# Graph-attention and FFN kernel: FFN weight groups run for two graphs at a time, over all eight groups twice, with the layers' pieces moved and the weights' sums of squares on ScalarE

**Profile.** How to read it: one execution, slowest core, us unless ns; L and a number is a source line. 1 busy time by engine, 2 the same in 40 slices (tenths; PEclk the granted TensorE clock), 3 DMA queues, 4 the chain that set the end, 5 groups by cost and what they waited for, 6 DMA issues and landing times.

```text
span 825.8 us, 9543 instructions
## 1 busy us (share of the span) xinstructions
PE 668.0 (81%) x3280; PEld 553.3 (67%) x3280; DVE 548.3 (66%) x1091; ACT 336.8 (41%) x566; POOL 162.6 (20%) x139
## 2 busy tenths in 40 slices
PE   0005778968997699969599697798989999999994
PEld 0004667746786578847598587686868888787994
DVE  8877797979976886787369846445452524345673
ACT  4535454554653264334344425161321505041561
POOL 0336132474605700611330000200000000001000
PEclk9999998979999899998799899899999999999998
DMA  8933077476289637989995606751331405052750
GB/s 269 313 131 115 30 243 264 166 158 162 102 288 262 151 128 282 250 234 369 372 232 198 230 1 210 274 154 52 102 102 49 135 23 175 25 158 98 229 180 29
DMA packets 94088, 143.38 MB, mean 174 GB/s; under 512 B 7634, under 2 KB 67154, under 8 KB 94036
## 3 DMA queue, kind: packets, MB, share of 16 engines
q1 hardware_dynamic: 84308, 115.44, 41.5%
q0 software_dynamic: 9728, 27.30, 14.4%
HBM read 115.42 MB, written 27.30 MB: 173 GB/s over the span
## 4 chain that ended last, share of the span: by engine, by line
PE 45%; DVE 27%; issue 12%; DMA 7%; ACT 4%; POOL 3%; SPq 0%; POOLq 0%; DVEq 0%; ACTq 0%
PE ps L746 17%; PE ps L728 15%; PE ps L1000 7%; DVE bn L245 3%; DVE ps L247 3%; PE ps L951 3%; DVE top_at L1039 3%; DVE top L1038 2%; DMA layer_rows<-y 2%; POOL x L233 2%; DVE diag L321 1%; DVE hT_lo L981 1%; ACT exp L964 1%; PE ps L300 1%; DMA fx<-layer_rows,token 1%
## 5 line engine op out<-in xcount | busy, mean ns | idle before, releaser
L746 PE MATMUL ps<-fxT_hi,fw_hi 128*128 128x512 f32 (+2 forms) x352 | 122.0, 347 | 3.5 <-DVE fxT_lo L570 2.5
L746 PE MATMUL ps<-fxT_hi,fw_lo 128*128 128x512 f32 (+2 forms) x352 | 121.4, 345 | 0.0
L746 PE MATMUL ps<-fxT_lo,fw_hi 128*128 128x512 f32 (+2 forms) x352 | 121.3, 345 | 0.0
L728 PE MATMUL ps<-fw_hi,hid_hi 128*128 128x512 f32 x256 | 105.1, 411 | 17.2 <-DVE fx L654 13.8
L1000 PE MATMUL ps<-w_hi,hT_hi 128*128 128x512 f32 x256 | 106.9, 417 | 0.0
L728 PE MATMUL ps<-fw_hi,hid_lo 128*128 128x512 f32 x256 | 103.6, 405 | 0.0
L728 PE MATMUL ps<-fw_lo,hid_hi 128*128 128x512 f32 x256 | 102.9, 402 | 0.0
L1000 PE MATMUL ps<-w_lo,hT_hi 128*128 128x512 f32 x256 | 102.8, 402 | 0.0
L1000 PE MATMUL ps<-w_hi,hT_lo 128*128 128x512 f32 x256 | 102.4, 400 | 0.0
L692 ACT ACTIVATE fw_hi<-fw 128x1024 fp32r<-128x1024 f32 x44 | 46.1, 1049 | 135.5 <-PE ps L728 135.5
L654 DVE TENSOR_TENSOR fx<-fx,ps 128x512 f32<-128x512 f32 x56 | 38.1, 686 | 79.5 <-PE ps L728 79.2
(11 more groups left out here) (225 smaller groups left out, 1297.6 us busy)
## 6 DMA issues: line engine op xcount, KB each, us to landing
fw<-in_L_ffn_W_dram SPq DMA_DIRECT2D x88, 512.0 KB, 4.6
xa<-in_x_dram SPq DMA_DIRECT2D x32, 512.0 KB, 4.8
x<-in_x_dram SPq DMA_DIRECT2D x8, 2048.0 KB, 11.7
out_dram<-x SPq DMA_DIRECT2D x32, 512.0 KB, 5.3
layer_rows<-y SPq DMA_DIRECT2D x16, 512.0 KB, 4.5
x<-in_L_xattn_W_dram SPq DMA_DIRECT2D x8, 512.0 KB, 7.3
cs<-in_ctx_dram SPq DMA_DIRECT2D x16, 256.0 KB, 3.6
y<-in_L_xattn_W_dram SPq DMA_DIRECT2D x2, 512.0 KB, 7.7
```

The source lines that it names most:

```text
L728: ins = e.matmul(ps[:, 2 + r % 2], hids[w][:, j, b * P:(b + 1) * P], w2s[x][:, j, h * HALF:(h + 1) * HALF], start=(j == 0 and n == 0), sto ...
L746: ins = e.matmul(ps[:, j % 2, at], w1s[w][:, j % 2, kk], fxT[x][:, kk, at], start=(kk == 0 and i == 0), stop=(kk == KD - 1 and i == 2))
```

**Starting point.**

| what | value |
|---|---|
| median of 3 runs | 833.08 us (832.43 to 836.71) |
| profiled execution | 827.65 us, span 825.8 us |
| PE busy | 668.0 us (81%), 3280 matmuls |
| DVE busy | 548.3 us (66%) |
| ACT busy | 336.8 us (41%) |
| POOL busy | 162.6 us (20%) |
| HBM read, written | 115.42 MB, 27.30 MB |
| chain that ended last | PE 45%, DVE 27%, issue 12%, DMA 7%, ACT 4%, POOL 3% |
| granted TensorE clock, mean | 0.95 of full speed |

**Computes.**

```python
def gat_layer(x, adj, W, a_self, a_neigh, b):        # 8 heads, 128 outputs each
    feat = jnp.einsum('nf,hfo->hno', x, W)
    attn_self = jnp.einsum('hno,ho->hn', feat, a_self)
    attn_neigh = jnp.einsum('hno,ho->hn', feat, a_neigh)
    e = jax.nn.leaky_relu(attn_self[:, :, None] + attn_neigh[:, None, :], 0.2)
    e = e + -1.0e10 * (1.0 - adj)[None]
    out = jnp.einsum('hnm,hmo->hno', jax.nn.softmax(e, axis=-1), feat) + b[:, None, :]
    return jax.nn.elu(jnp.transpose(out, (1, 0, 2)).reshape(out.shape[1], -1))

def ffn(x, Wr, br, W1, b1, W2, b2):                  # W1 1024 x 4096, W2 4096 x 1024
    logits = (x @ Wr + br)[..., 0]
    weights, idx = jax.lax.top_k(logits, 128)        # 128 of 1024 tokens per graph
    perm = jnp.argsort(idx, axis=1)
    tokens = jnp.take_along_axis(idx, perm, axis=1)
    fx = jnp.take_along_axis(x, tokens[..., None], axis=1)
    h = jax.nn.gelu(fx @ W1 + b1, approximate=False)
    rw = jnp.take_along_axis(jax.nn.softmax(weights, axis=1), perm, axis=1)
    return x.at[bidx, tokens].add(rw[..., None] * (h @ W2 + b2))

# x: 4 x 1024 x 1024; ctx: 4 x 1024 x 256; adj = layernorm(x); all float32
x = x + gat_layer(gat_layer(ctx, adj, W0, ...), adj, W1, ...)   # per graph
x = x + ffn(layernorm(x), ...)
```

**Change tried.** The FFN takes graphs 0 and 1 through all eight groups (passes 0 to 7), then graphs 2 and 3 through all eight (passes 8 to 15), always 256 columns in the up-projection and four blocks in the down-projection; every weight is loaded and split twice. The FFN starts once graphs 0 and 1 are turned; graph 2's turning goes into pass 0, and graph 3's additions, norms, ranks and tokens are spread over passes 1 to 7. In the layers, the sums of squares of the weights go from VectorE to ScalarE, layer 1 of the first slot waits for each split weight tile in its turn, and listing, turning, placing, argmax, gathers of rows and sums of squares of the context stand at other places.

```diff
-EARLY = 3
+FIRST = 2
-    PASSES = NGRP + EARLY
+    PASSES = 2 * NGRP
     def early(p):
-        return isinstance(p, int) and p < EARLY
-
-    def late(p):
-        return isinstance(p, int) and p >= NGRP
+        return isinstance(p, int) and p < NGRP
 
     def graphs_of(p):
-        return range(0, B - 1) if early(p) else range(B - 1, B) if late(p) else range(B)
+        return range(0, FIRST) if early(p) else range(FIRST, B)
...
     def downs(p):
...
+        return p * (2 * FIRST)
 
     def chunk_of(p, j):
-        return (p - NGRP if late(p) else p) * FG + j
+        return p * FG + j if early(p) else p * FG + (j - NF)
...
+    def passes(e, turn):
+
+        for p in range(NGRP + 2):
             turn(p)
-        with e.Fori(unrolled, NGRP - 1) as p:
+        with e.Fori(NGRP + 2, PASSES - 1) as p:
             turn(p)
-        for p in range(NGRP - 1, PASSES):
-            turn(p)
+        turn(PASSES - 1)
...
     def pe(e, beside=None):
...
-            full = isinstance(p, int) and p == EARLY
+            full = isinstance(p, int) and p == NGRP - 1
...
-                if full and j == 0:
+                if isinstance(p, int) and p == NGRP and j == 0:
                     e.wait_ge(fx_lo, 2 * B)
...
-        e.wait_ge(fx_lo, 2 * (B - 1))
-        passes(e, turn, EARLY + 2)
+        e.wait_ge(fx_lo, 2 * FIRST)
+        passes(e, turn)
...
         def pe_layer1(e, b, S, between=None):
...
-                if kk == KD // 2 and between:
-                    between(e)
+                if between:
+                    between(e, kk)
+                if n == 0:
+                    e.wait_ge(w1_lo, kk + 1)
...
-        def dve_bound_weights(e, i):
+        def act_bound_weights(e, i):
...
-            done(e.tensor_tensor_reduce(out=junk, in0=part, in1=part, scale=1.0, scalar=0.0, op0=ALU.mult,
-                                        op1=ALU.add, accum_out=bounds[:, col:col + 1]))
+            if i:
+                e.wait_ge(weights_squared, i)
+            e.activation(junk, part, ACT.Square, accum_out=bounds[:, col:col + 1]).then_inc(weights_squared, 1)
...
-                    if b < 2:
-                        sp_square(e, b * SLOTS + S)
+                    if b in (1, 2):
+                        sp_square(e, (b - 1) * SLOTS + S)
...
-                s.pool_x1(e, b)
+                s.pool_x1(e, b, range(NT // 2))
+                if next_weights:
+                    e.wait_ge(next_weights, 32)
+                elif b + 2 < B:
+                    pool_rows(e, b + 2)
+                s.pool_x1(e, b, range(NT // 2, NT))
...
-            s.dve_consts(e)
-            for c in range(4, KD - 1):
-                w1_low(c)
+            w1_low(4)
             dve_turned(e, 0)
             for c in range(KD):
+                if c == KD - 1:
+                    dve_turned(e, 1)
                 dve_layer0(e, 0, c)
...
-                    else:
-                        for i in range(KI + H):
-                            if (2, 3, 3, 4, 4, 4, 4, 5, 6, 7)[i] == S:
-                                dve_bound_weights(e, i)
...
             f.dve_turned(e, 0)
             f.dve_turned(e, 1)
-            f.dve_sum(e, 2)
-            f.dve_turned(e, 2)
+
+            TILES_AT = {(1, FG): 0, (1, FG + 1): 1, (1, FG + 2): 2, (2, 2): 3, (2, FG): 4, (2, FG + 1): 5,
+                        (2, FG + 2): 6, (3, 2): 7}
+            LAST_RANKS_AT = {(4, FG + 3): 0, (5, 2): 1, (5, 3): 2, (5, FG): 3, (5, FG + 1): 4, (5, FG + 2): 5,
+                             (6, 2): 6, (6, 3): 7}
 
             def beside(e, p, at):
...
+                if (p, at) == (0, FG):
+                    f.dve_sum(e, 2)
+                if (p, at) == (0, FG + 3):
+                    f.dve_turned(e, 2)
+                if (p, at) in TILES_AT:
+                    s.dve_tile(e, B - 1, TILES_AT[p, at])
+                if (p, at) == (3, FG):
+                    s.dve_norm(e, B - 1, 0)
+                if (p, at) == (4, FG):
+                    s.dve_norm(e, B - 1, 1)
+                if (p, at) in LAST_RANKS_AT:
+                    s.dve_rank(e, B - 1, LAST_RANKS_AT[p, at])
...
-                if p == EARLY and at == 3:
+                if (p, at) == (8, 3):
                     dve_bounds(e)
-                if p == EARLY and at == FG + 1:
+                if (p, at) == (8, FG + 1):
                     dve_bound_sums(e)
-                if p == EARLY + 1 and at == FG:
+                if (p, at) == (9, FG):
                     dve_verdict(e)
...
                     act_layer1(e, b, S)
-                    if 1 <= b * SLOTS + S <= B * NT // 2:
-                        act_square(e, b * SLOTS + S - 1)
+                    if not b:
+                        for i in range(KI + H):
+                            if (0, 0, 1, 1, 2, 3, 4, 5, 6, 6)[i] == S:
+                                act_bound_weights(e, i)
+                    if SLOTS < b * SLOTS + S <= SLOTS + B * NT // 2:
+                        act_square(e, (b - 1) * SLOTS + S - 1)
```

More of the change, by code:

```diff
@@ L225, in make_ending, with pool_x1 @@
     s.sp_x = sp_x
-    def pool_x1(e, b):
+    def pool_x1(e, b, tiles=range(NT)):
         rows, first = rows_of(b)
-        for t in range(NT):
+        for t in tiles:
             if t % (NT // 2) == 0:
@@ L467, in turn @@
                 beside(e, p)
-        passes(e, turn, EARLY + 1)
+        passes(e, turn)
     f.sp = sp
@@ L546, in turned_bank @@
     def turned_bank(q):
-        return (0, 1, 5, 6, 2, 3, 5, 6)[q]
+        return q if q < 2 else 5 + q % 2
     def pe_turned(e, b):
         e.wait_ge(fx_made, b + 1)
+        if b >= 2:
+            e.wait_ge(fx_lo, 2 * b)
         for q in (2 * b, 2 * b + 1):
@@ L642, in turn @@
             for r, (b, h) in enumerate(blocks_of(p)):
-                if first and r in (3, 4):
-                    w1_low(e, FG + r - 3, r - 3, False)
+                if first and r >= 2:
+                    w1_low(e, FG + r - 2, r - 2, False)
                 e.wait_ge(down_made, downs(p) + r + 1)
                 part = acc[:, b, h * HALF:(h + 1) * HALF]
-                if isinstance(p, int) and p == (EARLY if b == B - 1 else 0):
-                    if r == 0 or b == B - 1:
+                if isinstance(p, int) and p in (0, NGRP):
+                    if r == 0:
                         e.wait_ge(bias_in, 16)
-                        e.wait_ge(fx_turned, 2 * (b + 1) if b == B - 1 else 2 * (B - 1))
+                        e.wait_ge(fx_turned, 2 * FIRST if first else 2 * B)
                     e.tensor_tensor(part, b2[:, h * HALF:(h + 1) * HALF], ps[:, 2 + r % 2], ALU.add).then_inc(added, 1)
@@ L654, in turn @@
                     e.tensor_tensor(part, part, ps[:, 2 + r % 2], ALU.add).then_inc(added, 1)
-                if h and isinstance(p, int) and p == (PASSES - 1 if b == B - 1 else NGRP - 1):
+                if h and isinstance(p, int) and p in (NGRP - 1, PASSES - 1):
                     e.wait_ge(added, downs(p) + r + 1)
@@ L700, in turn @@
                 e.activation(hids[0][:, j, at], hid[:, j % 2, at], ACT.Copy).then_inc(hid_hi, 1)
-                if isinstance(p, int) and p == EARLY and j == 2:
+                if isinstance(p, int) and p == NGRP - 1 and j == 2:
                     e.wait_ge(wl_soft, 1)
@@ L1190, in pool_rows, with pool_places @@
                                      ).then_inc(cx_in, 16)
+        def pool_places(e, b):
             e.wait_ge(table_out, (b + 1) * 16)
@@ L1215, in dve_bounds @@
             e.wait_ge(att_in, 64)
+            e.wait_ge(weights_squared, KI + H)
             dve_bound_rest(e)
@@ L1355, in sync @@
             e.wait_ge(l1_made, B * SLOTS)
-            f.sp_first_down(e, (0, 1))
+            f.sp_first_down(e, (0,))
             sp_rows(e, B - 1, CT - 1)
+            f.sp_first_down(e, (1,))
+            f.sp_bias_down(e)
             f.sp_first_down(e, (2, 3))
-            s.sp_x(e, B - 1, halves=(1,))
-            f.sp_bias_down(e)
             e.wait_ge(argmax_out, B * 16)
@@ L1365, in beside @@
             def beside(e, p):
-                if p == EARLY - 1:
-                    for t in range(NT):
+                if p == 1:
+                    s.sp_x(e, B - 1, halves=(1,))
+                if p in (6, 7):
+                    for t in range((p - 6) * NT // 2, (p - 5) * NT // 2):
                         s.sp_base(e, B - 1, t)
@@ L1380, in gpsimd @@
             pool_rows(e, 0)
+            pool_places(e, 0)
             pool_twice(e, 1)
@@ L1384, in gpsimd @@
                     x1(b - 1)
+                if b == 0:
+                    pool_rows(e, 1)
                 if b + 1 < B:
-                    pool_rows(e, b + 1)
+                    pool_places(e, b + 1)
                 if b + 2 < B:
@@ L1396, in gpsimd @@
             e.wait_ge(f.w2_in[FG - 1], 16)
-            x1(B - 1)
+            x1(B - 1, f.w1_in[FG - 1])
             f.pool_tokens(e, B - 1)
@@ L1457, in vector @@
                     dve_low0(e, 0, c - 1)
-                if c == 2:
```

(85 more changed lines are left out.)

28 lines of the change are left out of this document (4 added, 24 removed).

**Effect.** The kernel now needs 5.3% less time.

| what | before | after |
|---|---|---|
| median | 834.85 us (4 runs, 832.43 to 836.71) | 790.72 us (4 runs, 788.01 to 793.91) |
| ratio, 95% interval | | 0.9474 (0.9427 to 0.9522) |
| profiled execution, span | 827.65 us, 825.8 us | 790.71 us, 788.8 us |
| PE busy, matmuls | 668.0 us (81%), 3280 | 657.6 us (83%), 3760 |
| DVE busy | 548.3 us (66%) | 580.1 us (74%) |

The medians lie 44.1 us apart, the two spans 37.0 us: the profiled execution of the kernel before (827.65 us, mean granted clock 0.950) was 7 us under its own median, that of the kernel after was at its median. Of 20 other executions of the kernel before, timed beside the experiments, the shortest (828.58 us) had a mean granted clock of 0.950 too and the longest (837.65 us) 0.937, so the missing 7 us go with a lower clock. The traces account for the 37.0 us.

The account below looks back on a forecast made before the run. The prediction took TensorE to bound the kernel from 405.41 us, with gaps where VectorE serves graph 3. FFN 14 us less, start about 11 earlier, layers some 10: 35 us off 833 gave 798 us, range 775 to 822.

Parts of the forecast that it names:

- The start without graph 2: At the FFN's start: not waiting for graph 2's gathered rows lets the FFN begin about 11 us earlier.
- Twice the passes for "nearly nothing" on TensorE: In the FFN: 16 new passes at 22.8 us take 365 us, the eleven old ones without stalls about 370 us.
- 28 us of stalls in the old first three passes: Old passes 0 to 2: 129 us held some 28 us of stalls, from graph 3's pieces packed into three passes.
- 1.2 us a pass for chunks that outrun the splitting: In FFN passes: a 24-matmul chunk lasts 2.9 us, the two splits behind it 2.4 us; 19 us added in all.
- The 12 us for norms, bounds and verdict: In the new FFN: an allowance of 12 us added to the passes for norms, bounds and verdict.
- the FFN's gain of 14: New FFN: 365 + 19 + 12 + 10 for the end = 406 us, 14 less than the old 420 us.
- the strongest counter-case: In the FFN: splitting cannot keep pace with chunks and twice-read weights; passes take 26.5 us, total 840 us; slower given 0.05.
- the sum of 420 us for the old FFN: Old FFN: 129 us for passes 0 to 2, 226 for 3 to 7, 65 for graph 3's passes and last scatter.
- The layers, said to gain 10 us by squares taken off VectorE: In the layers, where VectorE is the usual releaser: eleven microseconds of squares taken off it gain some 10 us.

**Why the prediction was right, and where its steps missed.**

**The main cause.** The kernel became 44 us faster by the medians (834.85 to 790.72 us), 37.0 us by the two profiled spans, and the largest part of it is the FFN's new schedule: put alone on the old layers it took 801.6 us, three quarters of the gain. By the two traces the 37.0 us are three parts. The FFN from its first up matmul to its last down block went from 409.6 to 391.4 us (18.2): by unheld times 7.1 us because no up-projection is 128 columns wide any more, 11.0 us because TensorE lost less time to waits and a lower clock (39.2 us before, 28.2 after). The gap between the last layer matmul and the first up matmul went from 14.1 to 3.9 us (10.2). The layers ended at 382.6 instead of 391.3 us (8.7). The stretch behind the last block took 10.8 us in both.

**The start without graph 2, said to bring about 11 us: right.** Before, the last layer matmul ended at 391.3 us, and TensorE waited for graph 2's gathered rows to be normalized and turned, with 8.72 us idle at a stretch, until the FFN began at 405.4; the change cut this gap by 10.2 us. With that wait put back in the kernel after, TensorE idled 8.28 us, the FFN started 10.4 us later and the span grew by 8.0 us. The FFN itself was 2.6 us shorter there, mainly because the first down weight, asked for as the layers end, lands in that gap instead of holding the first up-projection (16.6 us in the kernel after, 14.5 with the wait put back, 11.5 unheld).

**Twice the passes for "nearly nothing" on TensorE: right, and it rests on the width.** The prediction had 370 us for the old eleven passes without stalls and 365 for the new sixteen. With unheld spacings (those of matmuls that nothing holds) they come to 370.3 and 363.2 us, although 480 more matmuls run. The old kernel spent 96 matmuls of each part on 128 columns, in 32 us of up-projection, and these start 0.111 us apart where 256 columns start 0.12 apart. Grouping three graphs and then one (384 and 128 columns), with the same sixteen passes, weights and sum of columns and graph 2 turned ahead of the FFN, took 830.8 us, against 798.6 for the same kernel grouped two and two. The FFN grew by 33.7 us; the unheld up-projections alone differ by 34.8. The Trainium skill, "TensorE: Matmul & The Clock Gate", section "LDWEIGHTS (loading the stationary operand)", gives the time of a weight load as its columns / 1.2, which makes an estimate of 107 ns for 128 weight columns. The 111 ns spacing at 128 columns, only 9 ns under that at 256, agrees with a floor of that size, but no run here changed the weight load alone. The Trainium skill, "TensorE: Matmul & The Clock Gate", section "Back-to-back issue gap", gives about 81 ns at 128 columns and 131 ns at 512 as sustained spacing; here the rows show 111 and 227 ns, and the measurement decides.

**28 us of stalls in the old first three passes: right; that they would nearly vanish: wrong in size.** They took 128.9 us, 28.5 over their unheld sum. The longest wait, in the third pass, stood behind an addition of VectorE:

```profile
518.37 0.79 PE L728 MATMUL ps<-fw_hi,hid_hi 128*128 128x512 f32 x1 [6.42 <-DVE fx L654]
```

The new passes 0 to 7 still lose 19.6 us, of which 5 are new (the first down weight, and the clock behind that wait) and most of the rest stands beside graph 3's norms, ranks and choice at the block boundaries: the down-projections of passes 3, 4 and 6 took 13.4, 13.5 and 15.9 us instead of 11.2. That packing is what costs was shown the other way: the same pieces pushed into passes 1 to 4 made the kernel 17 us slower than the 790.7 us (808.0 us), with pass 2 at 40.8 us, VectorE's tiles standing between the splits that TensorE waits for. The passes that hold the checks on bounds lost about the same in both kernels (10.5 us in passes 3 to 7 before, 8.6 in passes 8 to 15 after).

**1.2 us a pass for chunks that outrun the splitting: wrong.** The prediction added 19 us because a chunk of 24 matmuls takes 2.9 us and the two splits behind it 2.4; but 2.4 fits into 2.9, and the term had no other reason. Passes 10 to 15, which carry no pieces of graph 3 and no bounds, took 22.7 us each (22.9 the last), 11.5 and 11.2, the unheld sum. The 12 us for norms, bounds and verdict were too few by 16 (28.2 us lost in all). That the two errors nearly cancelled is luck: 31 us of losses were forecast and 28.2 measured, so the FFN's gain of 14 came out as 18.2. Since the splitting kept pace, the strongest counter-case, passes of 26.5 us and 840 us in all, did not come either.

**One row misread.** The prediction let passes 3 to 7 end at 760.5 us and take 226; the row at 760.50 is an addition of VectorE inside pass 7, and the passes ended at 765.9 and took 231.5. The 5 us only moved from the stretch behind them, so the sum of 420 us for the old FFN stands.

**The layers, said to gain 10 us by squares taken off VectorE: right amount, wrong reason.** The traces show 8.7 us, and 11 us of span stand between the kernel after and the FFN schedule alone. But with the ten squares of the weights back on VectorE the layers ended only 2.7 us later and the span grew by 2.5 us, while layers that were left unchanged ended up to 2.0 us later from one trace to the next. So most of the gain has another source: the new order of the layers' pieces, as far as the waits below show it. That order was not tried alone, and this cause stays argued. Waits of TensorE in the layers of the kernel before, then after (waiting line, releaser, us in total, times, longest):

```profile
PE ps L951 <- DVE cxT_lo L929: 18.4, 4, 6.3
PE ps L1171 <- DVE listed_rows L1148: 7.0, 4, 2.0
...
PE ps L951 <- ACT exp L964: 4.1, 11, 0.7
...
PE ps L995 <- DVE y L1018: 1.9, 1, 1.9
```

```profile
PE ps L990 <- DVE y L1015: 10.9, 3, 4.2
PE ps L946 <- ACT exp L959: 8.6, 12, 1.8
PE ps L946 <- DVE cxT_lo L924: 5.6, 3, 2.8
...
PE ps L1168 <- DVE listed_rows L1145: 1.5, 1, 1.5
```

The waits for the turned context and for the list of rows fell by 12.8 and 5.5 us, as their pieces stand earlier in VectorE's order; 9.0 us came back as waits for layer 1's output, whose addition stands behind them now, and 4.5 us as waits for ScalarE's exponentials. At the end of the first three graphs the kernel after led by 11.5 us, at the end of the last by 8.7.

**The total.** 798 us was forecast and 790.7 measured. Of the 7 us between them, 2 are the spans' (37.0 gained against 35 forecast), and the other 5 are that the sum was taken off the median of 833.08 us, while the rows came from an execution of 827.65 us. Executions of the kernel before that took longer had a lower mean granted clock (0.937 at 837.65 us, 0.950 at 828.58); in which stretch they lost it is not seen in any trace.

**What to carry to other kernels.**

When a product of many small groups is split over passes, count matmuls by their measured spacing at each width. Here 96 matmuls of 128 columns took 10.7 us and of 256 columns 11.5, so grouping evenly (256 and 256 columns) beat a wide group and a narrow one (384 and 128) by 34 us. It also beat the mixed schedule of the kernel before by 7 us of unheld time, with 480 more matmuls and 21 MB more of weights. Spread the side work of the engine that feeds TensorE so that its work in no pass exceeds the pass; VectorE busy for 23.6 of 25 us cost a pass 1.4 us, and the same side work packed (35.5 us in a pass) cost 17 us. Start a long stage on what is ready, and check what that start then waits for next: here a weight that was asked for only when the layers ended cost 5 us of the first pass.

**What the runs showed of the hardware.**

- A float32 matmul with its own weight load started 0.111 us after the last one at 128 columns, 0.12 at 256, 0.174 at 384 and 0.227 at 512, with the clock granted at 1.00.
- Idle stretches of TensorE can cost twice. With graph 2 turned ahead of the FFN, TensorE was idle for 8.28 us, the granted clock of the 18 us window around that was 0.72, and the first up-projection took 14.5 us instead of 11.5, with 0.8 us of waits inside it. With the graphs grouped three and one, the first up matmul of a chunk waited 2.57 us in a pass of 128 columns; the clock was at 1.00 ahead of it and at 0.66 over the 18 us that hold the wait:

```profile
707.00:713.00 6.00, 6.00 (x30) 4.91 (x29) 4.68 (x13) 2.77 (x5) 0.00 (x0) 1.00 1.05 333
713.00:731.00 18.00, 15.43 (x95) 15.29 (x94) 12.10 (x35) 7.63 (x12) 0.00 (x0) 0.66 0.66 206
```

```profile
720.65 0.47 PE L742 MATMUL ps<-fxT_hi,fw_hi 128*128 128x128 f32 x1 [2.57 <-DVE fw_lo L575]
```

  That up-projection took 18.3 us, its neighbours 11.3 and 10.7. 0.66 over the window means that part of it ran at the lower level, 1.2 GHz, and part at 2.4 GHz. A wait does not always cost as much: in the kernel after TensorE waited 2.82 us at 637.17 us, and the mean granted clock of that pass was 0.94.
- 21 MB more of weights were read (115.42 to 136.39 MB), and passes 10 to 15 took their unheld time while the DMA engines moved 190 to 198 GB/s (windows of 50 us from 650 to 750 us). Earlier two weights came late: the first down weight (9.09 us from issue to landing, 5 us lost) and an up weight of the third pass (17.05 us in the chain of waits, 0.7 us of waiting on TensorE).
